# Convolution bias folded into a tap, its silu as one operation, one FFN copy on another engine, and a new list order on every engine

## The diff under test

- The convolution's bias goes into the first tap on GpSimd (`* w + b` in place of `* w`), and the taps write their results in the order that the silu had made while reading; the silu is then one ScalarE operation over 128x512 in place of four of 128x128 with a bias each.
- The second half of the FFN's hidden values is copied out of PSUM, with its bias, by ScalarE (four operations of 128x128) in place of VectorE (one of 128x512).
- Steps 0 and 1 of each tile's scan are whole in place of halved.
- The lists of all engines are in a new order: most pieces stay at their step or move by one to three steps, GpSimd's splitting and FFN pieces work on another tile, and the lists run from 9 tiles ahead to 6 behind (8 and 5 before).

```diff
-AHEAD, BEHIND = 8, 5
+AHEAD, BEHIND = 9, 6
-WHOLE = (2, 3, 4, 5, 6, 7, 14, 15)
+WHOLE = (0, 1, 2, 3, 4, 5, 6, 7, 14, 15)
...
 @block.tensor
-                    if t == 1 and j.on(-1):
-                        c_products(j, -1, 3)
...
+                    if t == 0 and j.on(-1):
+                        c_products(j, -1, 3)
...
-                    if t == 9 and j.on(1):
-                        exponents(j, 1, 0)
...
+                    if t == 10 and j.on(1):
+                        exponents(j, 1, 0)
...
 @block.scalar
-                    for m in range(MI):
-                        last = S.activation(u[:, j.slot(k + 3, RING), m, :].rearrange("p (g h b) -> p h g b", h=4, g=4),
-                                            cu[:, m, :].rearrange("p (h g b) -> p h g b", h=4, g=4), ACT.Silu,
-                                            bias=prow("conv_b")[:, m:m + 1])
-                    last.then_inc(s_u, 1)
+                    S.activation(flat(u[:, j.slot(k + 3, RING), :, :]), flat(cu[:, :, :]), ACT.Silu).then_inc(s_u, 1)
...
+                    if t == 10 and j.on(-2):
+                        hidden_copy(j, -2)
...
+            def hidden_copy(j, k):
+
+                act.wait_ge(s_hm, j.count(k, 2))
+                act.wait_ge(s_q, j.count(k - 2))
+                for m in range(MF // 2, MF):
+                    last = S.activation(hid[:, j.slot(k, 2), m, :], G1[:, P * (m - 4):P * (m - 3)], ACT.Identity,
+                                        bias=zb[:, m:m + 1])
+                last.then_inc(s_hidB, 1)
...
 @block.vector, def mid (between the two operations of a scan step)
+                if t == 4 and j.on(-1):
+                    dve.wait_ge(s_c, j.count(-1, 4))
+                    dve.wait_ge(s_vT, j.count(-2))
+                    V.tensor_tensor(v[:, :], Y[:, :], sg[:, :], MUL).then_inc(s_v, 1)
...
-                if t == 7 and j.on(-2):
-                    dve.wait_ge(s_hm, j.count(-3, 2, 1))
-                    dve.wait_ge(s_q, j.count(-4))
-                    hidden_half(j, -2, 0).then_inc(s_hidA, 1)
...
 def post (after a scan step)
-                if t == 4 and j.on(-1):
-                    dve.wait_ge(s_c, j.count(-1, 4))
-                    dve.wait_ge(s_vT, j.count(-2))
-                    V.tensor_tensor(v[:, :], Y[:, :], sg[:, :], MUL).then_inc(s_v, 1)
...
-                if t == 10 and j.on(-2):
-                    dve.wait_ge(s_hm, j.count(-2, 2))
+                if t == 7 and j.on(-2):
+                    dve.wait_ge(s_hm, j.count(-3, 2, 1))
                     dve.wait_ge(s_q, j.count(-4))
-                    hidden_half(j, -2, 1).then_inc(s_hidB, 1)
+                    hidden_half(j, -2, 0).then_inc(s_hidA, 1)
...
 @block.gpsimd, def taps
-                for k in range(K):
+                by_strip = lambda ap: ap.rearrange("p (g h b) -> p h g b", h=4, g=4)
+                by_step = lambda ap: ap.rearrange("p (h g b) -> p h g b", h=4, g=4)
+                for m in range(MI):
+                    G.tensor_scalar(by_strip(cv[:, 0, m, :]), by_step(hs[:, m, c0:c0 + P]),
+                                    prow("conv_w")[:, K * m:K * m + 1], prow("conv_b")[:, m:m + 1], MUL, ADD)
+                for k in range(1, K):
                     for m in range(MI):
-                        last = G.tensor_scalar(cv[:, k, m, :], hs[:, m, c0 + B * k:c0 + B * k + P],
+                        last = G.tensor_scalar(by_strip(cv[:, k, m, :]), by_step(hs[:, m, c0 + B * k:c0 + B * k + P]),
                                                prow("conv_w")[:, K * m + k:K * m + k + 1], 1.0, MUL, MUL)
```

More of the change, by code:

```diff
@@ L292, in body @@
             def body(j):
[L293 to L301, removed]
+                if j.on(8):
+                    sp_.wait_ge(s_xT, j.count(6))
+                    slot = j.slot(8, 2)
                     for i in range(4):
-                        sp_.dma_start(xn[32 * i:32 * (i + 1), slot, :], x_t[bass.ds(j.tile(7), 1), i, :, :, :]
+                        sp_.dma_start(xn[32 * i:32 * (i + 1), slot, :], x_t[bass.ds(j.tile(8), 1), i, :, :, :]
                                       .rearrange("n h b c -> (n h) b c")).then_inc(m_xn[slot], 16)
-                    if j.tile(7) == 0:
+                    if j.tile(8) == 0:
                         load_weights()
-                    if 2 <= j.tile(7) < 4:
-                        load_a_rows(j.slot(7, 2))
-                    if j.tile(7) == 4:
+                    if 2 <= j.tile(8) < 4:
+                        load_a_rows(j.slot(8, 2))
+                    if j.tile(8) == 4:
                         load_more_weights()
@@ L316, in body @@
                                       .rearrange("n h b c -> (n h) b c")).then_inc(m_xk[slot], 16)
[L317 to L323, removed]
+                if j.on(-5):
+                    sp_.wait_ge(s_ln2, j.count(-5))
+                    slot = j.slot(-5, 2)
+                    for g in range(4):
+                        sp_.dma_start(out_t[bass.ds(j.tile(-5), 1), :, g, :, :].rearrange("n h b c -> (n h) b c"),
+                                      ot[32 * g:32 * (g + 1), slot, :]).then_inc(m_out[slot], 16)
+                if j.on(3):
+                    store_parts(j, 3, 0)
+                if j.on(3):
+                    store_parts(j, 3, 1)
+                if j.on(3):
+                    slot = j.slot(3, 2)
+                    sp_.wait_ge(s_xb, j.count(1, TS))
                     sp_.sem_inc(s_passed, 1)
-                    sp_.wait_ge(m_pw, j.count(2, 16 * 6))
+                    sp_.wait_ge(m_pw, j.count(3, 16 * 6))
                     for q in range(3):
@@ L394, in body @@
                 for t in range(TS):
-                    if t == 1 and j.on(-1):
-                        c_products(j, -1, 3)
-                    if t == 2 and j.on(-4):
-                        ffn_down(j, -4, (5, 6))
-                    if t == 8 and j.on(-2):
+                    if t == 1 and j.on(-4):
+                        ffn_down(j, -4, (3, 4))
+                    if t == 4 and j.on(0):
+                        pe.wait_ge(s_xkTe, j.count(0))
+                        if j.tile(0) == 0:
+                            pe.wait_ge(s_set["dve"], DVE_SETUP)
+                            pe.wait_ge(m_in, 16 * N_LOADS)
+                        pe.wait_ge(s_x1Te, j.count(-2))
+                        T.matmul(G2[:, :], xkT[:, 0, :], win[:, 0, I:2 * I], start=True, stop=False)
@@ new lines, in body @@
+                    if t == 6 and j.on(2):
+                        pe.wait_ge(s_dt, j.count(2))
+                        pe.wait_ge(s_u, j.count(2))
+                        for m in range(MI):
+                            last = T.transpose(G0[:, P * m:P * (m + 1)], u[:, j.slot(2, RING), m, :], ident)
+                        last.then_inc(s_uT, 1)
+                    if t == 7 and j.on(-2):
+                        up(G1[:, 2 * P:4 * P], wf1, 0, 2, 4, x1T).then_inc(s_hm, 1)
+                    if t == 7 and j.on(0):
+                        for m in range(MI):
+                            T.matmul(Y[:, P * m:P * (m + 1)],
+                                     u[:, j.slot(0, RING), m, :], diagD[:, m, :], start=False, stop=False)
@@ L400, in body @@
+                    if t == 9 and j.on(-1):
+                        pe.wait_ge(s_v, j.count(-1))
+                        pe.wait_ge(s_sg, min_tile(j, 0, 1))
+                        for m in range(MI):
+                            last = T.transpose(G2[:, P * m:P * (m + 1)], v[:, P * m:P * (m + 1)], ident)
+                        last.then_inc(s_vT, 1)
+                    if t == 9 and j.on(-2):
                         pe.wait_ge(s_hidA, j.count(-2))
                         up(G1[:, 0:2 * P], wf1, 0, 4, 6, x1T)
-                    if t == 9 and j.on(0):
-                        pe.wait_ge(s_cbp, j.count(0))
-                        T.matmul(Y[:, :], cbp[:, :], xt[:, j.slot(0, RING), :], start=False, stop=False).then_inc(s_cbm, 1)
+                    if t == 11 and j.on(-2):
+                        up(G1[:, 2 * P:4 * P], wf1, 0, 6, 8, x1T).then_inc(s_hm, 1)
@@ L407, in body @@
                         out_proj(j, -1, (0, 1))
+                    if t == 12 and j.on(1):
+                        exponents(j, 1, 2)
+                    if t == 14 and j.on(6):
+                        up(G1[:, 2 * P:4 * P], win, 0, 2, 4, xT).then_inc(s_hs, 1)
+                        if j.tile(6) == 0:
+                            pe.wait_ge(s_set["dve"], CONSTANTS)
+                            T.matmul(Y[:, 0:2 * N], bc[0:N, :], lb[0:N, 0:2 * N], start=True, stop=True).then_inc(s_set["pe"], 1)
                     if t < TS - 1 and j.on(0):
@@ L411, in body @@
                         spread_x(j, 1, 0)
-                    if t == 0 and j.on(0):
-                        exponents(j, 0, 8)
-                    if t == 1 and j.on(-4):
-                        ffn_down(j, -4, (3, 4))
+                    if t == 0 and j.on(-1):
```

(173 more changed lines are left out.)

116 lines of the change are left out of this document (33 added, 83 removed).

## What the kernel has to compute

```python
proj = hidden_states @ in_proj_w.T
hs, gate = proj[..., :I], proj[..., I:]
x = depthwise_conv(transpose(hs), conv_w)          # 4 taps
u = silu(transpose(x + conv_b))
dt, Bm, Cm = rmsnorm of the parts of u @ x_proj_w.T
dt = softplus(dt @ dt_proj_w.T + dt_proj_b)
h = exp(dt * A) * h + dt * u * Bm                  # one step after another, 1024 steps
y = (sum over the state of h * Cm + u * D) * silu(gate)
x = layernorm(x + y @ out_proj_w.T)
hidden = x @ W1 + b1
q = hidden + quantum_phase * w_imag * sin(theta + 0.1 * hidden) * 0.1
out = layernorm(x + relu(q) @ W2 + b2)
```

## Where the time went without the edit

| | before |
|---|---|
| median of 3 runs | 2014.3 us (2012.32 to 2016.19) |
| profiled execution | 2012.67 us, its span 2010.9 us |
| TensorE (PE) busy | 1919.0 us, 95% |
| VectorE (DVE) busy | 1866.1 us, 93% |
| ScalarE (ACT) busy | 1804.4 us, 90% |
| GpSimd (POOL) busy | 1740.0 us, 87% |
| mean granted TensorE clock | 0.982 of full |
| chain that ended last | PE 56%, DVE 23%, issue 12%, ACT 6%, POOL 1% |

### Its profile

One profiled execution on the slowest core, in us unless ns is written; L12 is line 12 of the kernel. 1 busy time (PEld: TensorE's weight loads), 2 busy tenths in 40 slices (PEclk: granted clock), 3 DMA queues, 4 the chain that ended last, 5 costly groups with the idle time before them and its releaser, 6 DMA issues.

```text
span 2010.9 us, 40294 instructions
## 1 busy us (share of the span) xinstructions
PE 1919.0 (95%) x11398; PEld 1229.1 (61%) x11398; DVE 1866.1 (93%) x4477; ACT 1804.4 (90%) x2688; POOL 1740.0 (87%) x2566
## 2 busy tenths in 40 slices
PE   4689999999999999999999999999999999999984
PEld 4445666666666566666666666666666666665554
DVE  3699999999999999999999999999999999999981
ACT  3799999999999899999999999999999999999862
POOL 5758999999999989999999999999999999998645
PEclk7799999999999999999999999999999999999997
DMA  6433234234323423423432442343243234233300
GB/s 142 76 69 71 52 71 80 64 56 80 74 54 72 76 51 72 77 61 61 80 69 54 77 76 62 61 80 67 54 78 74 56 69 77 61 56 74 71 6 12
DMA packets 92572, 134.49 MB, mean 67 GB/s; under 512 B 12669, under 2 KB 88189, under 8 KB 89022
## 3 DMA queue, kind: packets, MB, share of 16 engines
q1 hardware_dynamic: 92350, 131.92, 33.7%
HBM read 71.57 MB, written 58.72 MB: 65 GB/s over the span
## 4 chain that ended last, share of the span: by engine, by line
PE 56%; DVE 23%; issue 12%; ACT 6%; POOL 1%; DVEq 0%; ACTq 0%; POOLq 0%
PE G L375 11%; DVE ah L804 9%; DVE X L809 9%; PE X L358 8%; PE Y L367 8%; PE E L351 7%; PE G L383 7%; PE G L389 5%; ACT dA L568 3%; PE G L485 3%; DVE xt L838 1%; PE G L444 1%; PE Y L468 1%; PE G L446 1%; PE Y L404 1%
## 5 line engine op out<-in xcount | busy, mean ns | idle before, releaser
L809 DVE SCALAR_TENSOR_TENSOR X<-X,bs,ah 128x256 f32<-128x256 f32 (+1 forms) x1536 | 835.5, 575 | 32.4 <-PE X L358 16.8
L804 DVE TENSOR_TENSOR ah<-X,dA 128x256 f32<-128x256 f32 (+1 forms) x1536 | 733.4, 506 | 20.7 <-ACT dA L568 2.9
L562 ACT ACTIVATE dA<-E 128x1024 f32<-128x1024 f32 x512 | 522.0, 1019 | 61.4 <-PE E L351 54.1
L568 ACT ACTIVATE dA<-dA 128x1024 f32<-128x1024 f32 x512 | 527.0, 1054 | 0.0
L358 PE MATMUL X<-rw,selX 96*128 96x512 bf16 x1024 | 392.1, 383 | 21.7 <-DVE ah L804 19.1
L1036 POOL TENSOR_SCALAR cv<-hs,prm 128x128 f32<-128x128 f32 x1024 | 365.1, 376 | 16.6 <-ACT hs L710 15.4
L351 PE MATMUL E<-rw,selE 96*128 96x512 bf16 x1024 | 306.3, 380 | 5.4 <-ACT dA L562 2.7
L358 PEld LDWEIGHTS X<-rw,selX 96*128 96x128 bf16 x1024 | 99.2, 97 | 299.4 <-DVE ah L804 154.8
L383 PE MATMUL G<-wf,kf 128*128 128x256 f32 x1024 | 263.6, 392 | 16.3 <-ACT kf L683 16.3
L367 PE MATMUL Y<-ah,cz 128*32 128x512 f32 x2048 | 272.7, 605 | 0.6 <-DVE v L864 0.4
L962 POOL TENSOR_SCALAR kf<-kf,amp,turn 128x128 f32<-128x128 f32 x512 | 220.5, 447 | 55.6 <-ACT kf L610 55.6
(11 more groups left out here) (149 smaller groups left out, 3287.0 us busy)
## 6 DMA issues: line engine op xcount, KB each, us to landing
row_store<-parts SPq DMA_DIRECT2D x384, 128.0 KB, 2.4
rw<-row_store SPq DMA_DIRECT2D x192, 256.0 KB, 6.5
xn<-in_x SPq DMA_DIRECT2D x256, 32.0 KB
xk<-in_x SPq DMA_DIRECT2D x256, 32.0 KB
out<-ot SPq DMA_DIRECT2D x256, 32.0 KB
wf<-in_w SPq DMA_DIRECT2D x2, 1024.0 KB, 7.8
rw<-a_parts SPq DMA_DIRECT2D x6, 256.0 KB, 7.5
win<-in_w_in SPq DMA_DIRECT2D x2, 512.0 KB, 4.5
```

Source lines behind the costliest of these rows:

```text
L562: S.activation(pair(j, k, t), E[:, :], ACT.Exp).then_inc(s_p1, 1)
L568: S.activation(pair(j, k, t), pair(j, k, t), ACT.Exp, scale=-1.0).then_inc(s_da, 1)
L804: V.tensor_tensor(ah[:, t % ASTEPS, c], X[(t - 1) % 2][:, c], dA[:, step_slot(j, 0, t), c], MUL).then_inc(s_ah, n)
L809: V.scalar_tensor_tensor(X[t % 2][:, c], X[t % 2][:, c], bs[:, j.slot(0, RING), t:t + 1], ah[:, t % ASTEPS, c], MUL, ADD).then_inc(s_h, n)
```

## A guess before measuring

With all engines close to full, VectorE's scan and TensorE's list were taken to bound the tile. It would fall to 29.3 us, 26 us less over 64 tiles, about 5 given back by additional passes: 1994 us, range 1966 to 2024.

## On the chip

New time over old: 0.9891, so faster.

The kernel takes 1991.9 us after the change (1990.88 to 1994.87, 4 runs) against 2013.31 us before in the same runs (2011.42 to 2016.19): ratio 0.9891, 95% interval 0.9879 to 0.9903. The prediction was 1994 us.

What follows compares the result with a forecast made beforehand.

Steps and rivals of the forecast that it cites:

- VectorE and TensorE set the pace in turns, so both have to become shorter.: Steady tile of 29.70 us: waits run through VectorE's scan for 17 us, then TensorE's list for 12.7; both must shorten.
- The copy stood in the stretch that TensorE sets, so only the whole steps act directly on the chain.: VectorE loses about 1.1 us per tile, 0.68 of it the copy in TensorE's stretch; only whole steps shorten the chain directly.
- The whole steps, counted as up to 0.43 us per tile: VectorE's second scan operation, steps 0 and 1: at most 2 x 0.485 - 0.754 = 0.22 us a step, 0.43 a tile.
- 0.4 us per tile, less 5 us for the two additional passes.: Whole kernel: 0.4 x 64 = 26 us less, of which two additional passes at the lists' ends return about 5.
- The tile of 29.70 us: The steady tile the forecast started from, expected to fall to 29.3 us and hardly below 29.0.
- ScalarE 0.6 us more.: ScalarE per tile: four copies add about 1.56 us, the single silu saves 0.96; 0.6 us more, 28.4 in all.
- The strongest way to the other side: GpSimd's permuted taps cost 3 us more per tile, needing 30.2; kernel about 2045 us; chance of slower by over 0.2%: 0.30.

## Afterwards

### Why the prediction was right, and where its steps were not

The forecast was 1994 us by way of a tile that falls by 0.4 us; 1991.9 us was measured, with a usual tile that fell from 29.38 to 29.09 us. That both engines had to become shorter was right; which part would do it was not, and that the number came within 2 us is in part luck.

*The main cause.* The gain comes from taking the second copy of the FFN's hidden values off VectorE in lists that can use it. With that copy alone put back on VectorE, behind step 11, and all else of the change kept, the kernel took 2021.96 us, 0.31% more than before; so without this relief nothing of the gain is left. No other place for the copy was tried. It needs the new order: with the old lists and the copy simply left out of VectorE the kernel took 2012.44 us, ratio 0.9983, and with all three changes of work in the old lists 2193.08 us, where TensorE waited 2.0 us per tile for ScalarE to empty the PSUM bank that the copy reads. The new order without the changes of work took 2014.31 us, ratio 1.0005. Neither the new order alone nor the relief alone gains more than 0.2%; together, with the single silu, they gain 1.1%. The order was only tested as one piece: which of its moves makes the relief count stays open.

*"VectorE and TensorE set the pace in turns, so both have to become shorter."* Right, and the strongest part of the forecast. Before, 0.89 us of TensorE's work per tile could be left out without any gain (ratio 1.0005). After the change the same work left out gave 1967.55 us, 24 us less: TensorE sets the pace now, its list has no gap (29.09 us busy of 29.09), and VectorE waits 0.5 us per tile for it. The shares were off: the forecast gave VectorE 17 us of the tile and TensorE 12.7, while in the trace VectorE works nearly without a pause for 24.2 us and only 5.1 us hang on TensorE.

*"The copy stood in the stretch that TensorE sets, so only the whole steps act directly on the chain."* The first half holds for the old lists: with the copy left out there, VectorE's wait for TensorE at step 12 grew from 0.26 to 0.67 us. The conclusion failed: the lists were changed at the same time, and in the new ones putting it back costs 0.46 us per tile. The whole steps, counted as up to 0.43 us per tile, gain nothing: with steps 0 and 1 halved again the kernel took 1986.81 us, some 5 us less than with them whole, and the usual tile stayed at 29.09. The two halves overlap at their ends (0.88 us for the pair, not 2 x 0.485), so twice the mean of a half less a whole does not give the saving; and at step 0 the whole pair leaves VectorE idle between its two operations, since there is no other piece to put between them.

*"0.4 us per tile, less 5 us for the two additional passes."* This is where the luck lies: the first term came out smaller, the second did not come, and the sum held. The tile of 29.70 us was an unusual one; the usual one is 29.38, and it fell by 0.29 us, 18 us in all. (With its longer tiles, the middle of the run fell by 0.38 us per tile, and the first three tiles took 3.9 us more; 8 us among them ran at a granted TensorE clock of 0.57.) The additional passes cost nothing that shows: what stands ahead of and behind the 63 tiles is 166.8 us after and 167.6 before.

*"ScalarE 0.6 us more."* Measured 0.49 for the copies and the silu. The term mattered more than the forecast said: with the four silus back the kernel took 2001.75 us, ratio 0.9936, because ScalarE then emptied TensorE's exponent bank 0.22 us late in each tile. The single silu pays for a good part of the copy on ScalarE: without it 0.64% of the gain of 1.09% is left. Four operations of 128 columns, 390 ns each by the rows, took 1.27 us where one of 512 took 0.62. The Trainium skill, "VectorE: DVE Perf Modes", in the section on the TRN2 errata, says that an operation of VectorE or ScalarE that reads SBUF pays a fixed latency each time, so that many small ones pay it often; the trace agrees (1.27 against 0.62 us), with the reservation that the four also read a bias and write in a permuted order.

*The strongest way to the other side*, permuted taps half again as long, did not come: they took 384 ns where they had taken 376, and those with the bias 453, 0.39 us more per tile in all.

### What to carry to other kernels

When two engines hold each other up in turns, find the two points where each waits for the other, and count only the work between them: taking away work that stands outside gained next to nothing here (0.89 us of TensorE's, 0.6 of VectorE's). A relief and a new order may each be worth nothing alone and something together, so test them together as well as singly, and give each part its own run back: here one part of a gaining change gained nothing, and seems to cost 5 us. Take the length of a tile from many tiles, not from one window.

### What the runs showed of the hardware

- An operation of 128x512 on VectorE and its two halves of 256 columns differ little when the halves follow each other closely: the pair of `X` halves stands as 0.88 us in the timeline, the whole as 0.75, and whole steps did not shorten the usual tile.
- A permuted write of 8-element runs costs GpSimd almost nothing: a tap of 128x128 takes 376 ns in the old lists and 381 in the new ones without it, 384 with it. A tap with a second per-partition operand, which it adds, takes 69 ns more (453).
- TensorE's granted clock was 0.57 of full over an 8 us stretch near the start of the kernel after. Its two levels are 1.2 and 2.4 GHz, and two products of 512 columns that start 0.86 us apart at full clock started 1.71 us apart there, so most of the stretch ran at the lower one. Just before, TensorE had waited four times for VectorE within 6 us (0.23, 0.33, 0.72 and 0.71 us). These waits do not explain the fall: in the kernel with the four silus back the same four stand at the same place, with the same lengths, and its granted clock there stayed at 1.00. What made the difference stays open.
